# A graph layer with attention on one core: other order of TensorE's work in the last four chunks of the middle stage, two x buffers, Alo on GpSimd throughout, the first mask first, late waits at the entry

## The diff under test

On TensorE the waits for the end of aggT and for M move behind the first `turn` and `residual`. In chunks 4 to 7 (`spread`) the order of TensorE becomes: q, residual of c + 2, two of the values, (in chunk 6: two score banks,) transposes of c + 1, the other two values; before, all four values came ahead of a residual that was cut in halves around the transposes. ScalarE and VectorE follow that order. The buffer xc becomes two, loaded two chunks ahead. The low parts Alo of chunks 6 and 7, which VectorE made, are made by GpSimd. In the first chunk GpSimd masks the diagonal block ahead of Alo and b0.

```diff
 # SyncE
-                    if c + 1 < NQ:
-                        sp.dma_start(xc[:, :, :], tiles_of(x, CT * (c + 1))).then_inc(x_loaded, 16)
+                    if c + 2 < NQ:
+                        sp.dma_start(xc[c % 2][:, :, :], tiles_of(x, CT * (c + 2))).then_inc(x_loaded[c % 2], 16)
 # GpSimd
                 for c in range(NQ):
-                    if c < HCH:
+                    if fast and c == 0:
+                        masked_diagonal(c)
+                    if c + 2 < NQ and not (fast and c >= HCH):
                         split_agg(c + 2)
                     if c + 2 < NQ:
                         with_b0(c + 2)
+                    if fast and 0 < c < HCH:
+                        masked_diagonal(c)
                     if fast and c < HCH:
-                        pool.wait_ge(adjd_loaded, 16 * CT * (c + 1))
-                        pool.tensor_tensor(adjd[:, :, :], adjd[:, :, :], penn[:, CT * c:CT * c + CT, :], ALU.add)\
-                            .then_inc(adjp_done, 1)
                         shares(slice(CT * c, CT * c + CT), nm_done, c + 1, z_link, c, dd_done,
                                ee_done, c + 1, z_done)
+                    if fast and c == HCH:
+                        split_agg(c + 3)
                     if c + 2 < NQ:
                         hidden_scales(c + 2)
+                    if fast and c == HCH - 1:
+                        split_agg(c + 3)
 # ScalarE, in chunks()
-                    if c + 2 < NQ:
+                    spread = fast and c >= HCH
+                    if c + 2 < NQ and not spread:
                         split_agg(c + 2)
+                    if spread:
+                        if c + 1 < NQ:
+                            hidden(c + 1)
+                        if c == HCH:
+                            split_agg(c + 3)
                         act.wait_ge(ring_full, ring[("O", c - HCH, 1)] + 1)
+                        values(c, 0, CT // 2)
+                        if c + 1 < NQ:
+                            split_hT(c + 1, ring, fast)
+                        else:
+                            attend(0)
+                        values(c, CT // 2, CT)
+                        if c == NQ - 1:
+                            attend_shares(0)
...
+                    if fast and c == HCH - 1:
+                        split_agg(c + 3)
 # VectorE, in chunks(); residual() is cut into residual() and hidden_moments()
-                    if HCH <= c and c + 2 < NQ:
-                        dve.wait_ge(a_hi, c + 3)
-                        dve.tensor_tensor(Alo[:, :, :], aggT[:, :, QW * (c + 2):QW * (c + 3)],
-                                          Ahi[:, :, :].bitcast(F32), ALU.subtract).then_inc(a_lo, 1)
...
+                    if spread:
+                        if HCH < c and c + 2 < NQ:
+                            residual(c + 2)
+                        values(c, 0, CT // 2)
+                        if c == NQ - 2:
+                            score_bank(0, 0)
+                            score_bank(0, 1)
+                        if c + 1 < NQ:
+                            split_hT(c + 1)
+                        if c == HCH:
+                            residual(c + 2)
+                        if c + 2 < NQ:
+                            hidden_moments(c + 2)
+                        values(c, CT // 2, CT)
+                    else:
+                        values(c, 0, CT)
 # TensorE, in chunks()
+                turn(0)
+                residual(1)
                 pe.wait_ge(acc_done, ACC_END)
                 pe.wait_ge(m_lo, 1)
                 pe.wait_ge(vec_done, DV - D)
-                turn(0)
-                residual(1)
...
                     tail = fast and c == NQ - 1
-                    if tail:
-                        pe.wait_ge(x1_done, CT * NQ)
-                        score_bank(0, 0)
-                        score_bank(0, 1)
...
+                    if spread:
+                        if c + 2 < NQ:
+                            residual(c + 2)
+                        values(c, range(CT // 2))
+                        if c == NQ - 2:
+                            pe.wait_ge(x1_done, CT * NQ)
+                            score_bank(0, 0)
+                            score_bank(0, 1)
+                        if c + 1 < NQ:
+                            turn(c + 1)
+                        values(c, range(CT // 2, CT))
+                        continue
+                    values(c, range(CT))
```

More of the change, by code:

```diff
@@ L209, in gnn_kernel @@
         hn = sb("hn", [P, CT, D], F32)
-        xc = sb("xc", [P, CT, D], F32)
+        xa = sb("xa", [P, CT, D], F32)
         regX = cursor[0]
@@ L219, in gnn_kernel @@
         cursor[0] = max(cursor[0], endR)
+        xc = [xa, sb("xb", [P, CT, D], F32)]
         offr = [sb(f"offr{i}", [P, HALF], F32, regR + 4 * HALF * i) for i in range(2)]
@@ L288, in gnn_kernel @@
         vec_done = sem("vec_done")
-        x_loaded = sem("x_loaded")
+        x_loaded = [sem(f"x_loaded{i}") for i in range(2)]
         xb_done = sem("xb_done")
@@ L498, in load_weights @@
                     sp.dma_start(Wraw[:, i, :, :], wt.rearrange("(k p) o -> p k o", p=P)).then_inc(w_loaded, 16)
-                sp.dma_start(xc[:, :, :], tiles_of(x, 0)).then_inc(x_loaded, 16)
+                for c in range(2):
+                    sp.dma_start(xc[c][:, :, :], tiles_of(x, CT * c)).then_inc(x_loaded[c], 16)
             load_x(0); load_row(0)
@@ L723, in with_b0 @@
             def with_b0(c):
-                pool.wait_ge(x_loaded, 16 * (c + 1))
+                pool.wait_ge(x_loaded[c % 2], 16 * (c // 2 + 1))
                 b0wide = b0row[:, :].rearrange("p (a d) -> p a d", a=1).to_broadcast([P, CT, D])
-                pool.tensor_tensor(xc[:, :, :], xc[:, :, :], b0wide, ALU.add).then_inc(xb_done, 1)
+                pool.tensor_tensor(xc[c % 2][:, :, :], xc[c % 2][:, :, :], b0wide, ALU.add).then_inc(xb_done, 1)
             def split_agg(c):
@@ L732, in split_agg, with masked_diagonal @@
                                    ALU.subtract).then_inc(a_lo, 1)
+            def masked_diagonal(c):
+                pool.wait_ge(adjd_loaded, 16 * CT * (c + 1))
+                pool.tensor_tensor(adjd[:, :, :], adjd[:, :, :], penn[:, CT * c:CT * c + CT, :], ALU.add)\
+                    .then_inc(adjp_done, 1)
             def chunks(fast):
@@ L945, in chunks, with values @@
                 ring = RING[fast]
+                def values(c, b0, b1):
+                    for b in range(b0, b1):
+                        n = ring[("v", c, b)]
+                        act.wait_ge(ring_full, n + 1)
+                        act.activation(Vh[:, CT * (c % HCH) + b, :], ps[4 + n % 4][:, 0:D], ACT.Copy)\
+                           .then_inc(proj_hi, 1)
                 split_hT(0, ring, fast)
@@ L962, in chunks @@
                                        bias=bqk[:, o:o + 1]).then_inc(proj_hi, 1)
-                    if c + 2 < NQ:
+                    spread = fast and c >= HCH
+                    if c + 2 < NQ and not spread:
                         split_agg(c + 2)
-                    ahead = CT if c == 0 else CT // 2 if c >= HCH else 0
-                    if fast and c >= HCH:
-                        act.wait_ge(ring_full, ring[("O", c - HCH, 1)] + 1)
-                    for b in range(CT):
-                        if b == ahead and c + 1 < NQ:
-                            hidden(c + 1)
[L972 to L982, removed]
+                    if spread:
[3 more added lines that the diff above has]
+                            split_agg(c + 3)
+                        act.wait_ge(ring_full, ring[("O", c - HCH, 1)] + 1)
+                        values(c, 0, CT // 2)
[7 more added lines that the diff above has]
+                    else:
+                        ahead = CT if c == 0 else CT // 2 if c >= HCH else 0
+                        values(c, 0, ahead)
+                        if c + 1 < NQ:
+                            hidden(c + 1)
+                        values(c, ahead, CT)
+                        if c + 1 < NQ:
+                            split_hT(c + 1, ring, fast)
                     if fast and c < HCH:
@@ L1184, in residual, with hidden_moments @@
                     dve.scalar_tensor_tensor(out=x1[c % 3][:, b, :], in0=ps[b // 2][:, D * (b % 2):D * (b % 2) + D],
-                                             scalar=dis[:, t:t + 1], in1=xc[:, b, :], op0=ALU.mult, op1=ALU.add)\
+                                             scalar=dis[:, t:t + 1], in1=xc[c % 2][:, b, :], op0=ALU.mult, op1=ALU.add)\
                        .then_inc(x1_done, 1)
+            def hidden_moments(c):
                 if c:
@@ L1264, in _ @@
             split(62)
-            split(63); split_M(); gather_tail(4); gather_tail(5); residual(0); gather_tail(6); gather_tail(7)
+            split(63); split_M(); gather_tail(4); gather_tail(5); residual(0); hidden_moments(0)
+            gather_tail(6); gather_tail(7)
             dve.wait_ge(flag_ready, 1)
```

(34 more changed lines are left out.)

## The program it belongs to

```python
h = relu(layernorm(x))
deg = adj.sum(axis=1);  dis = (deg + 1e-8) ** -0.5
x = x + (dis[:, None] * adj * dis[None, :]) @ h @ W.T + b     # first layer
h = relu(layernorm(x))                                         # second layer
q, k, v = h @ Wq.T + bq, h @ Wk.T + bk, h @ Wv.T + bv
a = where(same_graph, q @ k.T / 16, 0)
s = (a + adj + adj) * where(same_graph, 1, -1e6)
x = x + (softmax(s) * same_graph) @ v
```

## Where the time went without the edit

| | us |
|---|---|
| median of 3 runs (lowest, highest) | 718.34 (718.32, 718.62) |
| the profiled execution's own time | 716.72 |
| its span | 714.8 |
| PE (TensorE matmul) busy | 672.6 (94%) |
| DVE (VectorE) busy | 585.0 (82%) |
| ACT (ScalarE) busy | 437.6 (61%) |
| POOL (GpSimd) busy | 273.9 (38%) |

### Its profile

One profiled execution on the slowest core, in us unless ns is written; L12 is line 12 of the kernel. 1 busy time (PEld: TensorE's weight loads), 2 busy tenths in 40 slices (PEclk: granted clock), 3 DMA queues, 4 the chain that ended last, 5 costly groups with the idle time before them and its releaser, 6 DMA issues.

```text
span 714.8 us, 10078 instructions
## 1 busy us (share of the span) xinstructions
PE 672.6 (94%) x3733; PEld 577.7 (81%) x3733; DVE 585.0 (82%) x967; ACT 437.6 (61%) x492; POOL 273.9 (38%) x380
## 2 busy tenths in 40 slices
PE   1889799999999999999999999999899999999996
PEld 0667588788888888888888889988788988889886
DVE  5999997999999999899996588886676676676673
ACT  4768778866896877878611455664545445554452
POOL 5547572666556547575342555530000000000000
PEclk9999899999999999999999999999999999999999
DMA  8999998999999999999811122443655565555510
GB/s 330 422 426 414 410 424 346 401 403 350 419 421 384 420 408 385 404 421 346 276 48 45 32 81 86 148 145 103 236 186 168 177 207 173 171 188 189 171 53 18
DMA packets 43150, 186.48 MB, mean 261 GB/s; under 512 B 3895, under 2 KB 23512, under 8 KB 27608
## 3 DMA queue, kind: packets, MB, share of 16 engines
q1 hardware_dynamic: 43096, 185.78, 68.3%
HBM read 179.47 MB, written 6.29 MB: 260 GB/s over the span
## 4 chain that ended last, share of the span: by engine, by line
PE 75%; DVE 13%; issue 4%; DMA 3%; POOL 2%; ACT 1%; SPq 0%; DVEq 0%; POOLq 0%; ACTq 0%
PE ps L420 24%; PE ps L421 23%; PE ps L422 23%; PE ps L1709 4%; DVE alo L1040 3%; DMA row<-in_adj_dram 2%; DVE aggT L1125 1%; DVE mn L1096 1%; DVE aggT L1127 1%; POOL xc L726 1%; DVE mnb L1101 1%; DVE Wlo L1143 1%; DMA offr<-in_adj_dram 1%; DMA xc<-in_x_dram 1%; PE ps L1593 1%
## 5 line engine op out<-in xcount | busy, mean ns | idle before, releaser
L420 PE MATMUL ps<-ahi,Ghi 128*128 128x512 f32 x512 | 203.3, 397 | 25.1 <-POOL Glo L686 14.2
L421 PE MATMUL ps<-alo,Ghi 128*128 128x512 f32 x512 | 202.3, 395 | 0.0
L422 PE MATMUL ps<-ahi,Glo 128*128 128x512 f32 x512 | 202.2, 395 | 0.0
L1040 DVE TENSOR_TENSOR alo<-raw,ahi 128x2048 fp32r<-128x2048 f32 (+1 forms) x65 | 162.2, 2524 | 5.5 <-ACT ahi L827 3.5
L420 PEld LDWEIGHTS ps<-ahi,Ghi 128*128 128x128 f32 x512 | 98.0, 191 | 48.0 <-POOL Glo L686 14.3
L812 ACT ACTIVATE row<-row 128x4096 f32<-128x4096 f32 (+1 forms) x32 | 112.4, 3514 | 7.9 <-DMA row<-in_adj_dram 7.8
L422 PEld LDWEIGHTS ps<-ahi,Glo 128*128 128x128 f32 x512 | 98.0, 191 | 20.8
L421 PEld LDWEIGHTS ps<-alo,Ghi 128*128 128x128 f32 x512 | 98.0, 191 | 20.3
L694 POOL CAST ahi<-raw 128x2048 fp32r<-128x2048 f32 x32 | 70.0, 2189 | 53.6 <-PE ps L422 47.5
L827 ACT ACTIVATE ahi<-raw 128x2048 fp32r<-128x2048 f32 (+1 forms) x33 | 61.3, 1860 | 31.9 <-PE ps L422 28.1
L420 PE MATMUL ps<-Vh,PTh 128*128 128x256 f32 x256 | 74.4, 291 | 3.2 <-DVE PTl L1384 3.2
(11 more groups left out here) (164 smaller groups left out, 1301.0 us busy)
## 6 DMA issues: line engine op xcount, KB each, us to landing
row<-in_adj_dram SPq DMA_DIRECT2D x30, 2048.0 KB, 11.4
raw<-in_adjT_dram SPq DMA_DIRECT2D x56, 1024.0 KB, 8.8
adjr<-in_adj_dram SPq DMA_DIRECT2D x16, 1024.0 KB, 5.3
offr<-in_adj_dram SPq DMA_DIRECT2D x15, 1024.0 KB, 5.1
raw<-in_adjT_dram SPq DMA_DIRECT2D x16, 512.0 KB, 7.1
xg<-in_x_dram SPq DMA_DIRECT2D x16, 256.0 KB, 7.5
row<-in_adj_dram SPq DMA_DIRECT2D x4, 1024.0 KB, 10.8
xc<-in_x_dram SPq DMA_DIRECT2D x8, 512.0 KB, 3.9
```

The source lines that it names most:

```text
L420: e.matmul(o, lh, rh, start=first, stop=False)
L421: e.matmul(o, lh, rl, start=False, stop=False)
L422: return e.matmul(o, ll, rh, start=False, stop=last)
L1040: dve.tensor_tensor(alo[w % RAWS][:, part], raw[w % RAWS][:, part], ahi[w % RING_A][:, part].bitcast(F32), ALU.subtract).then_inc(lo_dve, 1)
```

## Forecast, written ahead of the run

The prediction took TensorE to bound the middle stage, with only 4.9 us of waits; 718.3 - 2.5 (entry and first mask) + 0.2 (last four chunks) = 716.0 us, range 714.6 to 718.0.

## Timing with the edit

New time over old: 0.9973, so close to no change.

| | before | after |
|---|---|---|
| median of 22 runs, us | 718.33 | 717.47 |
| lowest to highest | 714.76 to 722.59 | 713.81 to 718.98 |
| ratio after / before, 95% interval | | 0.9973 (0.9961 to 0.9985) |
| the profiled execution's own time and span | 716.72, 714.8 | 717.67, 715.8 |

By the ratio the change takes 1.9 us off (718.33 x 0.0027), with an interval of 1.1 to 2.8 us; the means of the two sets of 22 runs (718.62 and 716.92) differ by 1.7 us, the medians by only 0.86. The single runs of either kernel scatter over 5 to 8 us, so the two profiled executions, of which that of after is the longer, have to be compared stage by stage. The middle stage is measured on TensorE, between starts of matmuls: from the last matmul of the aggregation to the first of O(0), from there to the last of O(3), and from there to the last of the values.

What follows compares the result with a forecast made beforehand.

Steps and rivals of the forecast that it cites:

- The entry and the first mask give 2.5 us: Entry and first chunk: late waits save 0.8 us, the earlier mask more than 1.4 us; about 2.5 us with a small wait.
- a small wait behind them: First chunk on TensorE, behind the waits for aggT and Ed: counted into the about 2.5 us, without its own size.
- No more than 4.9 us can be won: Middle stage, 395 to 503 us: TensorE waits only 4.9 us in all, so the change can take away no more.
- The next three chunks pass it on: Three chunks behind the first: they run without a wait on TensorE, so they pass on the about 2.5 us.
- The last four chunks come out even: Last four chunks: new Alo(6) wait of some 2.7 us against old waits of 2.5; counted 0, some tenths of KTl either way.
- The last stage keeps its length: Last stage: starts from the same end of the ring and keeps its length, no change in time.
- The way to end slower: Chunks 5 to 7: Alo(6) wait makes hn and KTl waits re-form, 1.7 us; mask brings half; 719.7 us, slower 0.07.
- the 0.2: Last four chunks: the term added in the sum, beside new waits of 2.7 us against old ones of 2.5.

## Looking back

### Why the prediction was right in direction and near in size

The prediction was 716.0 us in a range of 714.6 to 718.0, 2.3 us below before; the median was 717.47 us, and the ratio of 0.9973 (0.9961 to 0.9985) stands for 1.9 us. The main cause: TensorE bounds the middle stage, the eight chunks between the aggregation and the attention of the second 2048 rows. The late waits at the entry together with the first mask make it 2.5 us shorter, and the new order in the last four chunks gives 0.7 back.

*The entry and the first mask give 2.5 us.* Measured 2.48 on TensorE from the end of the aggregation to the first diagonal product O(0) (22.53 us before, 20.05 after), and 2.47 with these two parts alone put into the kernel before. The late waits alone give 1.00 of it, the mask the rest. One term of this sum was wrong and did no harm: the two waits that went are 0.78 and 1.37 us, 2.15 together, and the rest was to come from a small wait behind them. That wait, 0.2 us for PTdl, stayed. The difference came from the way in which the profile counts a wait.

*The profile shows less of a stop than it costs.* The view counts a wait from the end of the matmul before it. The last matmul before the wait of 2.21 us starts at 463.51 and takes 0.28 us, and the next starts at 466.01; where nothing holds them, such matmuls start only 0.11 to 0.12 us apart. So this stop costs 2.38 us, 0.16 to 0.17 more than the wait shown, and the one of 1.42 us costs 1.58 (482.98 to 484.68). Two stops fewer at the entry are worth 2.15 + 2 x 0.16 = 2.47 us.

*No more than 4.9 us can be won.* The prediction took this ceiling from the sum of the waits. It does not hold, for the same reason: with two further moves on GpSimd, told below, the middle stage fell from 106.73 to 101.03 us, by 5.70. Seven stops went, with 4.6 us of waits shown and 0.16 us more for each, 5.7 in all.

*The next three chunks pass it on.* Yes: 44.90 us before, 44.98 after.

*The last four chunks come out even.* This is the step that failed, by 0.7 us: they took 40.00 us where they had taken 39.30. The old waits of 2.5 us, for the hidden rows hn, for Alo and for KTl, went, as forecast. The new wait for the low part Alo(6) of the aggregated rows was forecast at 2.7 us and measured at 2.21; its mechanism was right, since moving Alo(6) on GpSimd ahead of the layernorm scales of chunk 5 takes the wait away, and 2.50 us with it. The term that was mis-sized is KTl, the low part of the transposed hidden rows. The prediction allowed some tenths for it, and said of the second x buffer that it takes a wait off GpSimd and VectorE and not off TensorE. Measured was one wait of 1.42 us for KTl of chunk 6. It came from the place where the addition of b0 to x stands in GpSimd's list: that of chunk 7 stood behind the scales of chunk 6, ended 2.3 us after VectorE was ready for it, and VectorE does its residual ahead of KTl in the new order. With that addition moved into a gap in which GpSimd had idled for 3.75 us, the last four chunks took 38.54 us in place of 40.00. What the second buffer is worth by itself was not run. With both moves they took 36.09 us, and the kernel 712.94 us against 718.55: so the new order, with its two x buffers, takes 3.2 us off these chunks once the two places in GpSimd's list, which cost 3.9, are mended. That the forecast came near is in part luck: the new wait for Alo was taken 0.5 us too long and the one for KTl over a microsecond too short. The waits shown by the profile add up to 1.2 us more than before in these chunks, but in two stops and not five; three stops fewer, at 0.16 us each, leave 0.7 us, as measured.

*The last stage keeps its length.* 212.2 and 212.3 us in the two profiled executions. As a rule it does not hold: it came out between 211.9 and 214.1 us in the traces of this study, and the first stage ended between 395.6 and 398.8. Kernels that differ from the others only in the middle stage were off by this much in their times: with the entry and the mask alone the middle stage was 2.55 us shorter and the time 1.1 us; with the new order alone the middle stage was 0.61 us longer and the time 2.8 us. So the change's own 1.9 us agree with the 1.70 us of the middle stage only within what the other stages scatter. Much of this scatter goes with the granted clock of TensorE. Of the 22 executions after the change, the eight with a mean granted clock of 0.989 or more took 713.81 to 716.28 us and the fourteen below it 716.30 to 718.98. In the first 100 us the granted clock was 0.93 in the two traces whose first stage ended last, at 398.5 and 398.8, and 0.95 in the other six. All five runs with the new order alone lay between 720.91 and 721.73 us, at clocks from 0.984 to 0.988, so part of this may belong to a kernel and not to a run; where it comes from stays open.

*The way to end slower.* It needed the waits for hn and KTl to form again, 1.7 us, beside the longer wait for Alo and half the mask's gain. KTl did, with 1.42 us; hn did not, and the mask brought all of its share. Its sum of 719.7 us was also 1.0 too high: 718.3 - 1.5 + 0.2 + 1.7 makes 718.7, as the 0.2 already holds the 2.7 us for Alo.

The Trainium skill, Perfetto Trace Analysis, section Optimization Strategy, says to look for the gaps on the engine that bounds the stretch and to find out what instruction ends each of them. The traces agree, and show how far back that goes: the gap of 1.42 us before KTl was ended by VectorE, and its cause stood two engines back, in the order of two pieces of work on GpSimd, which was busy for only 38% of the span.

### What to carry to other kernels

When work on the bounding engine is moved forward, look at each thing that it now needs earlier, and at what stands ahead of that in the list of the engine that makes it: an addition of 2.4 us that was ready to run stood behind scales that were not, on an engine that idled, and cost the bounding engine 1.4 us. A change of a few tenths of a per cent is judged from the length of its stage between two fixed instructions, which repeated here within about 0.1 us, and not from the whole time, which moved by 1 to 3 us with what happened in other stages. And a sum of shown waits is no ceiling for what can be won: each stop on TensorE cost 0.16 us more than its wait.

### What the runs showed of the hardware

**A small VectorE instruction held up by a long one on GpSimd.** VectorE in the kernel after the change, twice, and then the same instructions of the kernel before:

```profile
412.35 0.81 DVE L1422 TENSOR_SCALAR nmx<-mx 128x4 f32<-128x4 f32 x1
...
463.88 2.09 DVE L1319 TENSOR_TENSOR coef<-coef,ee 128x4 f32<-128x4 f32 x1
466.01 0.88 DVE L1389 SCALAR_TENSOR_TENSOR x<-ps,coef,x 128x256 f32<-128x256 f32 x2
```

```profile
412.85 0.17 DVE L1374 TENSOR_SCALAR nmx<-mx 128x4 f32<-128x4 f32 x1
...
463.66 0.16 DVE L1288 TENSOR_TENSOR coef<-coef,ee 128x4 f32<-128x4 f32 x1
```

Four columns took 2.09 us in place of 0.16, and ended at 465.97; GpSimd's Alo ran from 463.60 to 465.95. The 0.81 us ended at 413.16, GpSimd's addition of b0 at 413.13. The x rows behind coef, with one input in PSUM, ran beside the next GpSimd addition at 0.47 to 0.49 us each, as in the earlier chunks. The Trainium skill, SBUF — State Buffer, section "SBUF: two separate sides", says that VectorE and GpSimd share a pair of ports that whoever starts first holds for its whole instruction, against VectorE instructions with two SBUF inputs or in a two-port mode; the trace agrees, with the 2.09 us against 0.16. Here it cost TensorE nothing that the trace shows: behind the 0.81 us TensorE has no wait for Ed, and behind the 2.09 us VectorE waited 2.81 us for the values anyway.

**The clock after a wait of 2 us.** At the start of the last stage TensorE waits about 2 us for PTl in every one of these kernels. Stretches of 4 us (from:to and length in us, busy time of each engine, granted clock, share and rate of the DMA), first after the change, then with the entry and the mask alone, where the wait of 2.05 us ended at 508.96:

```profile
508.00:512.00 4.00, 2.62 (x17) 2.06 (x16) 2.98 (x5) 0.55 (x2) 0.00 (x0) 1.00 1.01 420
512.00:516.00 4.00, 3.27 (x22) 3.07 (x23) 2.46 (x7) 2.67 (x4) 0.00 (x0) 1.00 0.63 190
```

```profile
508.00:512.00 4.00, 3.04 (x15) 3.04 (x16) 2.20 (x6) 2.31 (x3) 0.00 (x0) 0.64 0.63 211
512.00:516.00 4.00, 4.00 (x28) 3.75 (x27) 2.15 (x8) 1.62 (x2) 0.34 (x2) 0.93 0.48 193
```

After a wait of 2.11 us the clock stayed at the upper level, 2.4 GHz; after one of 2.05 us TensorE worked at the lower, 1.2 GHz, until after 512: the mean is 0.64 to 512 and 0.93 in the next stretch. The traces with the new order alone and with b0 on x(7) first show the same fall (0.71 and 0.73 in one stretch of 4 us), and these three have the long last stages, 213.8 to 214.1 us against 211.9 to 212.6 in the other five. The new wait of 2.21 us for Alo(6) left the clock at 1.00 in the stretches of 4 us behind it. What decides it was not tested, and that the wait brings the fall is not shown.
